# VectorE's loop in a fused ViT tower: the branch back moved from the head of a chunk to the front of the attention's last division

**Profiler page.** The page is one execution under the profiler, slowest core; times in us unless marked ns, Lnnn a source line. Parts: engine busy times, 40 slices in busy tenths (PEclk is TensorE's granted clock), DMA queues, the critical chain, the costliest instruction groups (busy, mean ns, idle before and its releaser), DMA issues.

```text
span 2907.7 us, 55581 instructions
## 1 busy us (share of the span) xinstructions
PE 2131.7 (73%) x20869; PEld 1388.7 (48%) x20869; DVE 2069.7 (71%) x4277; ACT 1662.3 (57%) x1512; POOL 678.8 (23%) x563
## 2 busy tenths in 40 slices
PE   3567787877777777778777777777787867677678
PEld 3434353545454544535354545444353634356467
DVE  1588878786968688796869696877879796833233
ACT  0276666665747565666657575656666666733233
POOL 1212122222223121222222222212122120214034
PEclk6687878787888787887878788878788886878589
DMA  8414030403131120403040312103030000057455
GB/s 101 55 23 49 1 50 10 50 10 40 19 38 22 18 33 9 50 10 49 10 49 10 38 22 32 27 10 42 10 50 10 1 9 1 13 137 168 101 149 149
DMA packets 166503, 121.82 MB, mean 42 GB/s; under 512 B 40343, under 2 KB 157015, under 8 KB 166224
## 3 DMA queue, kind: packets, MB, share of 16 engines
q1 hardware_dynamic: 127632, 91.57, 21.1%
q0 software_dynamic: 14336, 14.46, 1.9%
q10 hardware_dynamic: 24256, 12.00, 1.6%
HBM read 95.64 MB, written 23.02 MB: 41 GB/s over the span
## 4 chain that ended last, share of the span: by engine, by line
PE 35%; DVE 33%; issue 15%; ACT 6%; POOL 5%; DMA 2%; SPq 1%; DVEq 1%; ACTq 1%; POOLq 0%
DVE kbuf L857 10%; PE psum L1603 5%; PE psum L1619 5%; DVE m L924 5%; DVE kbuf L865 4%; PE psum L1494 4%; POOL rstd L565 3%; ACT trig_buf L1289 3%; PE psum L1449 3%; PE psum L1429 2%; DVE bn L785 2%; PE psum L1585 2%; DVE x_room L798 2%; PE psum L1414 2%; DMA out_dram<-trig_buf,tail_ids 2%
## 5 line engine op out<-in xcount | busy, mean ns | idle before, releaser
L1222 ACT ACTIVATE trig_buf<-kbuf 128x2320 f32<-128x2320 int16 x512 | 1067.9, 2135 | 68.7 <-PE psum L1494 57.0
L1494 PE MATMUL psum<-trig_buf,trig_w 128*32 128x290 f32 x8192 | 697.5, 469 | 84.5 <-ACT trig_buf L1222 84.0
L857 DVE TENSOR_SCALAR kbuf<-x2T,lut_s,lut_b 128x580 int16<-128x580 f32 x1024 | 577.4, 627 | 86.9 <-issue 71.1
L1494 PEld LDWEIGHTS psum<-trig_buf,trig_w 128*32 128x32 f32 x8192 | 237.2, 120 | 393.4 <-ACT trig_buf L1222 160.7
L867 DVE TENSOR_SCALAR kbuf<-kbuf 128x4640 int16<-128x4640 int16 x256 | 355.9, 1390 | 8.8
L924 DVE TENSOR_REDUCE m<-psum 73x8 f32<-73x1160 f32 (+1 forms) x128 | 173.9, 1359 | 77.7 <-PE psum L1585 77.4
L1289 ACT ACTIVATE trig_buf<-psum 73x1160 f32<-73x1160 f32 (+1 forms) x128 | 145.0, 1133 | 146.0 <-PE psum L1603 146.0
L1603 PE MATMUL psum<-qk_room 32*73 32x145 f32 (+1 forms) x2048 | 145.7, 423 | 112.4 <-ACT trig_buf L1289 104.9
L589 POOL COPY packed_room<-patch_room 96x1144 f32<-96x1144 f32 x64 | 140.0, 2189 | 319.4 <-PE psum L1429 247.5
L865 DVE TENSOR_SCALAR kbuf<-kbuf 128x2320 int16<-128x2320 int16 x256 | 209.0, 816 | 4.6
L1429 PE MATMUL psum<-packed_room,patch_w_room 96*128 96x143 f32 x1024 | 159.8, 319 | 46.4 <-POOL packed_room L589 38.8
(11 more groups left out here) (335 smaller groups left out, 3503.0 us busy)
## 6 DMA issues: line engine op xcount, KB each, us to landing
patch_room<-in_x_dram SPq DMA_DIRECT2D x192, 143.0 KB, 4.7
patch_room<-in_x_dram SPq DMA_DIRECT2D x192, 142.3 KB, 6.4
expert_rows<-pad_rows SPq DMA_DIRECT2D x58, 129.0 KB, 7.8
patch_room<-in_L_ffn_W_dram SPq DMA_DIRECT2D x14, 256.0 KB, 3.6
trig_w<-in_L_ffn_W_dram SPq DMA_DIRECT2D x13, 256.0 KB, 3.4
patch_room<-expert_rows SPq DMA_DIRECT2D x12, 258.0 KB, 4.0
trig_w<-expert_rows SPq DMA_DIRECT2D x11, 258.0 KB, 4.5
patch_room<-in_L_ffn_W_dram ACTq DMA_DIRECT2D x10, 256.0 KB, 4.4
```

The costliest lines, as they stand in the source:

```text
L857: i = v.tensor_scalar(kbuf[:, b, 1, j], x2T[:, :], lut_s[:, n:n + 1], lut_b[:, n:n + 1], ALU.mult, ALU.add)
L1222: a.activation(trig_buf[:, g % 2, cs], kbuf[:, g % KB, cs], ACT.Sin, bias=MINUS_PI, scale=FROM_LUT).then_inc(t_act, 1)
L1494: i = mm(acc_ps[32 * j:32 * j + 32, half, 0:HALF], trig_w[:, at:at + 32], trig_buf[:, g % 2, cs, j, HALF * half:HALF * half + HALF], start ...
```

**Starting point.**

- time, median of 3 runs: 2899.67 us (2898.93 to 2900.01)
- profiled execution, its own time: 2909.45 us
- its span in the profile: 2907.7 us
- TensorE busy: 2131.7 us, 73%
- VectorE busy: 2069.7 us, 71%
- ScalarE busy: 1662.3 us, 57%
- GpSimd busy: 678.8 us, 23%
- chain that ended last, by engine: PE 35%, DVE 33%, issue 15%, ACT 6%, POOL 5%, DMA 2%

**Reference program.**

```
h = concat(cls_tok, tok(x))                    # patches @ W + b, class token, positions
h = h + attn0(layernorm(h))                    # linear attention, one inner gradient step
h = h + silu(cos_sum @ pcos + sin_sum @ psin)  # sums over sin/cos of x / (1 + |W_n|) + B_n, n = 0..63, from a table
h = h + attn1(layernorm(h))                    # causal softmax attention, then a norm
h = h + ffn1(layernorm(h))                     # softmax attention of 8 heads, norm, top-1 of 8 experts
```

**Patch.** VectorE's `body` is split in two: `ticks` (the 32 ticks and the preparation of the next chunk's first four index groups, with `silu` and `norm_stats` in it) and `closing` (from `softmax_end` to `t_out`). The ticks of round 3 are written out ahead of the loop, the loop holds the closing of round `i` and the ticks of round `i+1`, for `i` from 3 to 13, and the closing of round 14 is written out behind it. The order of VectorE's operations stays as it was. The other engines' programs are untouched.

```diff
-            def body(i, fronts=True, trigs=True, backs=True, routes=True, steps={}, end_steps={}, places=None):
+            def ticks(i, fronts=True, trigs=True, backs=True, routes=True, steps={}, places=None):
                 for tick in range(TICKS):
                     if fronts and tick == 2:
                         embed_out(i + 1)
...
                         silu(i)
                     if trigs and g == 1:
                         norm_stats(i)
+
+            def closing(i, trigs=True, backs=True, end_steps={}):
                 if backs:
                     softmax_end(i - 1)
                     if end_steps:
...
                 if backs:
                     t_out(i - 1)
 
+            def body(i, fronts=True, trigs=True, backs=True, routes=True, steps={}, end_steps={}, places=None):
+                ticks(i, fronts, trigs, backs, routes, steps, places)
+                closing(i, trigs, backs, end_steps)
+
             body(-1, trigs=False, backs=False, routes=False)
             body(0, backs=False, routes=False)
             body(1, routes=False)
             body(2)
-            with dve.Fori(3, CHUNKS - 1) as i:
-                body(i)
+            ticks(3)
+            with dve.Fori(3, CHUNKS - 2) as i:
+                closing(i)
+                ticks(i + 1)
+            closing(CHUNKS - 2)
             body(CHUNKS - 1, fronts=False, places=(TICKS - 1, 0, EARLY, CHUNKS - 3))
```

**Effect.** New time over old: 0.9839, so faster.

| | before | after |
|---|---|---|
| time, median of 3 runs | 2899.67 us | 2853.13 us (2850.67 to 2855.06) |
| ratio, 95% interval | | 0.9839 (0.9817 to 0.9862) |
| profiled execution, its own time | 2909.45 us | 2850.67 us |
| a round of the loop, mean of ten | 158.33 us | 153.51 us |

The change saves 46.5 us. The two profiled executions lie 58.8 us apart, since they happened to fall on different sides of their medians: 5.5 us of that are gone before the first of the sixteen divisions and 8.5 us behind the last but one, where nothing was changed. The ten rounds in the middle, each from one reciprocal of the division to the next, give 10 x (158.33 - 153.51) = 48 us, and that is the change.

A forecast was written before the change was run, and what follows sets the result against it. No engine is full; a round is a chain passing between engines, held by VectorE at the seam. Eleven returns at some 5.2 us save 57: 2900 - 57 = 2843 us, 8 times in 10 between 2822 and 2864.

The forecast's parts named there:

- the gaps in front of the first group of table indices (L857) stand on the chain, and vanish: At the seam of two rounds VectorE idles for issue, 71.1 us in ten times plus 8.9 us; ten returns should vanish.
- the return keeps its length and is hidden because VectorE waits 8.9 us at the new place: In front of the reciprocal, VectorE's 8.89 us wait for TensorE's transposes holds a 7.35 us return, 1.5 us to spare.
- The danger that the return follows the wait and costs 7.35 us ten times: Before the reciprocal, branch held until the semaphore: 73 us against 57 saved, 2916 us; slower by over 0.2% given 0.03.
- some 5.2 us a round are won, eleven times, 57 us in all: At the seam, of the 7.35 us gap a round gains some 5.2 us; eleven returns gain 57 us.
- the loss at some 2 us: Behind the gap, VectorE coming 7 us earlier waits about 2 us more, as TensorE and ScalarE set the pace.
- TensorE and ScalarE would set the pace behind the seam: Behind the gap their waits of 5.21 and 5.48 us are used up; their own work then makes VectorE wait.

**Why the prediction came near, and the step of it that was wrong.**

The change made the kernel 46.5 us faster (2899.67 to 2853.13 us). The main cause: the return of VectorE's loop (the branch back to its start) no longer runs while the next patches are being loaded. Beside these loads (DMA share 1.2) ten of the eleven returns had left VectorE idle for 6.6 to 8.9 us each, on the chain that sets the end. With the DMA engines idle a return at the same place leaves less than a microsecond: with the return put back at its old place and only the loads held back until it was over, the gaps were 0.72 to 0.84 us and the time 2834 us; with the return moved to another place beside the loads they were 4.3 to 7.9 us and the time 2914 us.

- **That the gaps in front of the first group of table indices (L857) stand on the chain, and vanish.** Right. Their 80 us in eleven waits are gone, and with the loop written out, so that VectorE never branches, the kernel took 2853.9 us: nothing of the return that could be measured is left at the new place.
- **That the return keeps its length and is hidden because VectorE waits 8.9 us at the new place.** This step failed. The return became short. With it put behind the division, a wait of 6.26 us hid it as well (2851.6 us), and among the eight maxima of the attention's scores, where VectorE waits 1.06 us, it opened no gap (2846.8 us). From the branch to the next instruction a return took 8.6 to 10.9 us at the old place beside the loads, and 2.7 to 3.0 us at the new one. What counts there is that the DMA engines stand at 0.00. The trace of before had this in it: the gaps were taken together as eleven of one kind, but the last, behind which nothing is left to load, was 0.97 us.
- **The danger that the return follows the wait and costs 7.35 us ten times.** It did not come; nothing of the return was to be seen behind the wait.
- **That some 5.2 us a round are won, eleven times, 57 us in all.** The size was a fifth too high, and that it came so near is in part luck. There were ten long returns, and a round gained 4.8 us in the trace, 48 us in all. The gaps of the ten returns took 7.9 us on average. Of that 3.1 us went back into the four index operations, which now run at the same time as two operations of GpSimd (the addition of a norm's beta and a patch copy) and take 5.12 us, in place of 2.06, in each of the ten rounds. Another 0.6 us went to TensorE, whose transposes, embedding and projection behind the reciprocal ended later, as the clock shows below; 0.8 us came back behind the embedding, mostly as the wait for ScalarE's copy fell away. The sum had put the loss at some 2 us and at another place, a longer wait for ScalarE; the one that came, GpSimd's, it did not have. The trace of before shows it in the rounds ahead of the loop, where no return stood between:

```profile
395.88 5.15 DVE L857 TENSOR_SCALAR kbuf<-x2T,lut_s,lut_b 128x580 int16<-128x580 f32 x4
```

- **That TensorE and ScalarE would set the pace behind the seam, where one round passes into the next, and VectorE wait for them.** This failed too in the changed kernel, and came about only where GpSimd's two operations were cut down (the addition to 8 of 128 columns, one image's copy to an eighth, so that part of the computation is left out): then the index operations took 2.05 us, VectorE waited 1.49 us for ScalarE's copy of the embedding, and the kernel took 2831.5 us. In the changed kernel that wait went from some 0.7 us to nothing: VectorE, stretched by GpSimd, was still the one waited for: TensorE's transposes stood 0.85 us for its masked scores.

The clock in the stretch behind the attention, where TensorE's transposes, embedding and projection run; the rows are stretch, length, TensorE busy, granted clock, DMA share and GB/s, of two rounds of the kernel before and then, in the second fence, of two rounds of the kernel after:

```profile
1163.00:1168.00 5.00, 5.00 (x45) 1.00 0.09 19
...
1320.00:1325.00 5.00, 5.00 (x32) 0.73 0.01 3
```
```profile
1143.00:1148.00 5.00, 5.00 (x31) 0.67 0.01 3
...
1297.00:1303.00 6.00, 6.00 (x41) 0.76 0.01 3
```

A granted clock of 1.00 is 2.4 GHz, 0.50 is 1.2 GHz; in all these rounds it is at or near 0.50 in the attention just before. Before the change some rounds had the high level from the start of this stretch, and in four of ten the addition of the projection came 6.0 to 6.1 us after the reciprocal, in the others 7.0 to 7.6; after it, it comes at 7.1 to 7.6 us in all ten. The mean moves from 6.82 to 7.42 us. Over one and the same stretch, 1.2 to 6.2 us behind the reciprocal, the granted clock was 1.00 in those four rounds before the change and 0.74 to 0.86 in the other six, and 0.74 to 0.83 in all ten after it. That the change did this is not shown: no run was made on it, and in the first round, ahead of the loop, the addition moved from 5.84 to 7.37 us as well.

Where the return loses its time stands in the traces as well. VectorE's branch back is in them as an instruction of its sequencer, on the line of the loop (L1155 before the change). These are pieces of the chain that ended last (start, us, what), first across the long return at 1333.1 us, then at the same place with the loads held back, where the line is L1157:

```profile
1330.92 0.06 DVEq L1155
...
1333.09 7.23 issue
1340.32 0.06 DVEq L1155
```
```profile
1302.80 0.06 DVEq L1157
...
1304.97 0.64 issue
1305.60 0.06 DVEq L1157
```

From the end of the branch to the sequencer's next instruction it is 9.34 us in the first and 2.74 us in the second. In both, 2.1 us of that are filled with operations that VectorE had been given before; the rest is the gap. In each of the 72 returns in all these traces one packet of 8 KB of instruction queue 14 lies between the two. In the 52 returns without loads beside them it starts 0.9 to 1.3 us after the branch, and the whole takes 2.70 to 3.05 us; in the ten long ones of the kernel before it starts 6.0 to 8.1 us after the branch, and the whole takes 8.6 to 10.9 us. The packet itself takes 0.3 to 0.6 us without loads and 0.9 to 1.0 us beside them, so most of what the loads cost is lost before it starts. It is VectorE's as far as the runs tell: with VectorE's loop written out queue 14 has 61 packets in place of 91, and the other instruction queue 185 as before. The Trainium skill, "Runtime: NRT & Kernel Launch", section "Instruction fetch mechanics", says that a taken branch to a target outside the two pages at hand must wait for a DMA that fetches the target's page; the one packet in every return agrees with that.

What stays open is what the packet waits for before it starts: that it stands in line behind the patches is an inference from the order of the packets and from the two runs in which the loads were held back or the return put beside them.

**What to carry to other kernels.**

A gap for issue at a loop's return is not a fixed price: look at the DMA share in the gap and at the gaps one by one, since one return without traffic beside it (0.97 us here, among ten of 6.6 to 8.9) tells what the others wait for. Either put the return where no loads run, or hold the loads back until it is over. What is left, under 3.1 us here from the branch to the next instruction, needs no long wait to hide in: 2.1 us of work in hand left a gap of 0.7 to 0.8 us, and a wait of 1.06 us left none. Writing the loop out won nothing over a well placed return (2853.9 against 2853.1 us). And when an engine is to come earlier where one round passes into the next, look at what the other engines will be doing at that new time.

**What the runs showed of the hardware.**

- From VectorE's branch to the next instruction of its sequencer a loop's return takes 2.70 to 3.05 us with the DMA engines nearly idle (share 0.01 to 0.04), and 5.4 to 10.9 us beside loads at a share of 0.8 to 1.2. Behind 2.1 us of work in hand it leaves a gap of 0.72 to 0.97 us with the DMA engines nearly idle; beside the loads the gaps were 4.3 to 8.9 us.
- VectorE's four index operations (TENSOR_SCALAR, 128x580 each) take 2.06 us alone and 5.12 us while GpSimd runs an addition of 2.65 us and a copy of 2.41 us; cut GpSimd's two down, and they take 2.05 us. In one such round (at 1310.16 us of the kernel after) the first of the four takes 1.82 us and ends 0.32 us after GpSimd's addition, the third takes 2.40 us and ends 0.33 us after its copy, and the other two take 0.57 us each. The Trainium skill, "SBUF — State Buffer", section "Who interferes with whom", says that VectorE and GpSimd share a pair of ports, that `tensor_scalar` is among the operations that can enter a mode which uses the pair, and that whichever engine issues first then holds it for its whole instruction while the other is blocked. The two operations that end with GpSimd's agree with that. That the index operations run in such a mode is not shown by any run here.
